# Four output tiles and one paired GpSimd loop in an adapter-plus-experts kernel

**Profiler page.** How to read it: one execution, slowest core, us unless ns; L and a number is a source line. 1 busy time by engine, 2 the same in 40 slices (tenths; PEclk the granted TensorE clock), 3 DMA queues, 4 the chain that set the end, 5 groups by cost and what they waited for, 6 DMA issues and landing times.

```text
span 473.0 us, 10705 instructions
## 1 busy us (share of the span) xinstructions
PE 418.7 (89%) x3096; PEld 384.2 (81%) x3096; DVE 303.0 (64%) x802; ACT 247.5 (52%) x593; POOL 221.9 (47%) x181
## 2 busy tenths in 40 slices
PE   3999999999999997769798989989989989889960
PEld 2999999999999996658697877878868878779840
DVE  2445879889788987915475664756746756655640
ACT  2445655455565367514556656556556656546450
POOL 0011211101201544155567767677667776676672
PEclk9999999999999999869899999999989999989995
DMA  7467676686776754368878878877778687797784
GB/s 247 174 213 219 199 246 218 209 245 228 231 205 202 247 144 97 73 141 184 168 138 145 156 129 157 154 126 156 117 148 146 136 166 120 152 143 136 134 154 64
DMA packets 37699, 78.85 MB, mean 167 GB/s; under 512 B 10256, under 2 KB 10640, under 8 KB 37024
## 3 DMA queue, kind: packets, MB, share of 16 engines
q0 software_dynamic: 16512, 39.64, 46.0%
q1 hardware_dynamic: 21152, 38.79, 26.3%
HBM read 50.90 MB, written 35.78 MB: 183 GB/s over the span
## 4 chain that ended last, share of the span: by engine, by line
PE 42%; DMA 28%; issue 10%; DVE 10%; ACT 3%; POOL 2%; SPq 1%; POOLq 1%; ACTq 0%; DVEq 0%
PE ps_xc L1134 20%; DMA rows<-xc_rows,gather_ix 15%; DMA out<-y_out,scatter_ix 10%; PE ps_rows L1242 3%; PE ps_y L1126 2%; PE ps_y L1127 2%; PE ps_y L1128 2%; ACT y_out L615 2%; DVE row_hot L807 2%; PE ps_lora L1126 2%; DMA bias_col<-in_base_bT 2%; PE ps_lora L1127 1%; PE ps_lora L1128 1%; POOL out L424 1%; DVE y_raw L1009 1%
## 5 line engine op out<-in xcount | busy, mean ns | idle before, releaser
L424 POOL DMA_INDIRECT out<-y_out,scatter_ix x70 | 114.4, 1635 | 59.2 <-ACT y_out L615 26.5
L416 POOL DMA_INDIRECT rows<-xc_rows,gather_ix x76 | 77.7, 1023 | 44.3 <-issue 20.8
L1126 PE MATMUL ps_hid<-g_hi,w_hi 128*128 128x256 f32 x288 | 81.7, 284 | 0.6 <-DVE g_lo L994 0.6
L1127 PE MATMUL ps_hid<-g_lo,w_hi 128*128 128x256 f32 x288 | 81.5, 283 | 0.0
L1128 PE MATMUL ps_hid<-g_hi,w_lo 128*128 128x256 f32 x288 | 81.5, 283 | 0.0
L1242 PE MATMUL ps_rows<-ident,rows 128*128 128x128 f32 x296 | 45.4, 287 | 23.8 <-DMA rows<-xc_rows,gather_ix 22.8
L1126 PE MATMUL ps_y<-w_hi,h_hi 128*128 128x512 f32 x144 | 62.6, 435 | 2.8 <-DVE h_lo L1001 2.1
L1009 DVE TENSOR_TENSOR y_raw<-ps_y,b_sb 128x512 f32<-128x512 f32 x72 | 49.6, 690 | 16.3 <-PE ps_y L1128 16.1
L1242 PEld LDWEIGHTS ps_rows<-ident,rows 128*128 128x128 f32 x296 | 32.2, 143 | 33.9 <-issue 25.5
L1127 PE MATMUL ps_y<-w_lo,h_hi 128*128 128x512 f32 x144 | 59.6, 414 | 0.0
L1128 PE MATMUL ps_y<-w_hi,h_lo 128*128 128x512 f32 x144 | 59.3, 412 | 0.0
(11 more groups left out here) (149 smaller groups left out, 826.5 us busy)
## 6 DMA issues: line engine op xcount, KB each, us to landing
x_in<-in_xT SPq DMA_DIRECT2D x32, 256.0 KB, 4.3
w_raw<-in_weights SPq DMA_DIRECT2D x16, 512.0 KB, 4.6
xc_rows<-xc SPq DMA_DIRECT2D x32, 256.0 KB, 2.3
out<-in_x SPq DMA_DIRECT2D x30, 256.0 KB, 3.9
b_sb<-in_b SPq DMA_DIRECT2D x8, 256.0 KB, 4.7
rows<-xc_rows,gather_ix POOLq DMA_INDIRECT x76, 4.3
out<-y_out,scatter_ix POOLq DMA_INDIRECT x70, 5.0
base_nat<-in_base_w SPq DMA_DIRECT2D x1, 1024.0 KB, 5.1
```

The source lines that it names most:

```text
L416: pool.indirect_dma_start(rows[a][:], None, xc_rows[0:EARLY_BATCHES * TB * P, :] if early else xc_rows, bass.IndirectOffsetOnAxis(ap=gathe ...
L424: pool.indirect_dma_start(out, bass.IndirectOffsetOnAxis(ap=ix[a][:, 0:1], axis=0), y[a][:], None, compute_op=ALU.add).then_inc(scattered[ ...
L1126: pe.matmul(dst, sta[0], mov[0], start=start, stop=False)
L1127: pe.matmul(dst, sta[0], mov[1], start=False, stop=False)
```

**Timings so far.**

| what | value |
|---|---|
| time, median of 3 runs | 475.51 us (470.89 to 476.62) |
| the profiled execution, its own time | 474.85 us |
| its span in the trace | 473.0 us |
| TensorE busy | 418.7 us, 89% |
| VectorE busy | 303.0 us, 64% |
| ScalarE busy | 247.5 us, 52% |
| GpSimd busy | 221.9 us, 47% |
| gathers, scatters from y_out | 76 and 70 |

**Computes.**

```python
# _L0_cond_ref
out = jnp.einsum('btc,oc->bto', x, W_base) + b_base
h = jnp.einsum('btc,erc->bter', x, As)
lora = jnp.einsum('bter,eor,be->bto', h, Bs, w)
return out + lora * SCALING
# _L0_ffn_ref, on that output
cos_scores = jnp.einsum('bsd,ed->bse', x_norm, c_norm)
route_scores = jnp.einsum('bsd,ed->bse', x, w_route)
gates = _top_k_softmax(cos_scores + route_scores, TOP_K)      # TOP_K = 2
h = jax.nn.gelu(jnp.einsum('bsd,edh->bseh', x, w1) + b1, approximate=False)
expert_out = jnp.einsum('bseh,ehd->bsed', h, w2) + b2
out = jnp.einsum('bse,bsed->bsd', gates, expert_out)
# and the whole: x + _L0_ffn_ref(_L0_cond_ref(x, ...), ...)
```

**Change tried.** The output tiles and scatter indices become four, chosen by the group's parity. ScalarE waits for the scatter two groups back, and GpSimd itself waits, ahead of a scatter, until the one of the group before with the same a has landed. GpSimd runs one loop over pairs of groups in place of a loop for each expert; so that the pairs come out even, an expert gets one more group where the sum is odd. Expert 0 has at least five groups, the last expert at least four. Groups 3 and 4 of expert 0 are gathered from its own list; the lists of the other experts are made after group 4 has been transposed. The last group stands outside the loops: down(g - 1) comes ahead of up(g), and no gather runs past the last group.

```diff
+        scatter_ix = sb(ctx, "scatter_ix", [P, 4], I32)
-        y_out = [sb(two, f"y_out{a}", [P, D], F32) for a in range(2)]
+        y_out = sb(two, "y_out", [P, 4 * D], F32)
...
-        def later_groups(eng, stage):
+        def later_groups(eng, stage, last_stage):
...
-                with eng.Fori(first + 2 if e else EARLY, last) as g:
+                with eng.Fori(first + 2 if e else EARLY + 1, last - 1 if e == E - 1 else last) as g:
                     stage(g, e, 2)
                 first = last
-            return first
+            last_stage(last - 1, E - 1)
+            return last
...
-            def scatter(g, a, ix=scatter_ix, y=y_out):
+            def scatter(g, a, odd_group):
+
+                slot = 2 * odd_group + a
+                pool.wait_ge(scattered[a], 16 * (g + 1))
                 pool.wait_ge(scatter_ix_done, 2 * g + a + 1)
                 wait_before(pool, (early_listed, 1), y_scaled, 2 * g + a + 3)
...
+            for a in range(2):
+                scatter(1, a, 1)
+            for a in range(2):
                 gather(4, a)
-            for a in range(2):
-                scatter(1, a)
-
-            def stage(g, e, place):
-                for a in range(2):
-                    gather(g + 2, a)
-                if place == 1:
-                    scattered_before(g - 1)
-                for a in range(2):
-                    scatter(g - 1, a)
...
+            for a in range(2):
+                scatter(2, a, 0)
+            for a in range(2):
+                gather(5, a)
+
+            pool.wait_ge(starts_step, 1)
+            last_pair = pool.value_load(pairs[0:1, 0:1], min_val=0, max_val=LIST // 4 * E - 2) + 1
+            with pool.Fori(2, last_pair) as i:
+                for odd_group in range(2):
+                    for a in range(2):
+                        gather(2 * i + 2 + odd_group, a)
+                    for a in range(2):
+                        scatter(2 * i - 1 + odd_group, a, 1 - odd_group)
+            for g, odd_group in ((2 * last_pair - 1, 1), (2 * last_pair, 0), (2 * last_pair + 1, 1)):
+                for a in range(2):
+                    scatter(g, a, odd_group)
...
+            def scale(g, a, first=False):
+
+                slot = g % 2 * 2 + a
                 act.wait_ge(y_biased, 2 * g + a + 3)
-                act.wait_ge(scattered[a], 16 * (g + 1))
+                wait(act, scattered[a], 16 * g)
+                if first and a == 0:
+                    act.wait_ge(scattered[1], 16 * (g + 1))
...
+            act.activation(gelu_ready[:], b1_sb[:, 0:1], ACT.Gelu)
...
+            step(vec.tensor_tensor(tiles_i[:], tiles_i[:], fewest[:], ALU.max))
+            step(vec.tensor_scalar(odd[:], tiles_i[:], 1, None, ALU.bitwise_and))
+            sums_to(odd_to[:], odd[:])
+            ...
+            step(vec.tensor_tensor(tiles_i[:], tiles_i[:], one_more[:], ALU.add))
+            sums_to(starts_f[:], tiles_i[:])
...
 # TensorE
+            for a in range(2):
+                down(2, a, 0)
+
+            up(3, 0)
+            for a in range(2):
+                turn_rows(4, a)
             make_lists(B - 1, range(1, E))
...
+            def last_stage(g, e):
+                for a in range(2):
+                    down(g - 1, a, e)
+                up(g, e)
```

More of the change, by code:

```diff
@@ L103, in adaln_moe @@
         gate_now = sb(ctx, "gate_now", [P, 2], F32)
-        scatter_ix = [sb(ctx, f"scatter_ix{a}", [P, 1], I32) for a in range(2)]
+        scatter_ix = sb(ctx, "scatter_ix", [P, 4], I32)
+        fewest = sb(ctx, "fewest", [P, E], I32)
+        odd = sb(ctx, "odd", [P, E], I32)
+        odd_to = sb(ctx, "odd_to", [P, E], F32)
+        odd_i = sb(ctx, "odd_i", [P, 1], I32)
+        odd_f = sb(ctx, "odd_f", [P, 1], F32)
+        one_more = sb(ctx, "one_more", [P, E], F32)
+        pairs = sb(ctx, "pairs", [P, 1], I32)
+        gelu_ready = sb(ctx, "gelu_ready", [P, 1], F32)
         early_from = sb(ctx, "early_from", [P, 1], F32)
@@ L172, in adaln_moe @@
         y_raw = [sb(two, f"y_raw{a}", [P, D], F32) for a in range(2)]
-        y_out = [sb(two, f"y_out{a}", [P, D], F32) for a in range(2)]
+        y_out = sb(two, "y_out", [P, 4 * D], F32)
         b2_sb = sb(two, "b2_sb", [P, E, D], F32)
-        sb(two, "to_routing", [P, 160], F32)
-        y_last = [sb(two, f"y_last{a}", [P, D], F32) for a in range(2)]
-        last_scatter_ix = [sb(two, f"last_scatter_ix{a}", [P, 1], I32) for a in range(2)]
         ps_hid = ps(two, "ps_hid", [P, FC, D])
@@ L265, in adaln_moe @@
         ROUTE, GATE, SLOT = 6, 4, 5
-        SETUP_STEPS = 18
+        SETUP_STEPS = 21
         block = ctx.enter_context(nc.Block())
@@ L418, in gather @@
                     .then_inc(gathered[a], 16)
-            def scatter(g, a, ix=scatter_ix, y=y_out):
+            def scatter(g, a, odd_group):
+                slot = 2 * odd_group + a
+                pool.wait_ge(scattered[a], 16 * (g + 1))
                 pool.wait_ge(scatter_ix_done, 2 * g + a + 1)
                 wait_before(pool, (early_listed, 1), y_scaled, 2 * g + a + 3)
-                pool.indirect_dma_start(out, bass.IndirectOffsetOnAxis(ap=ix[a][:, 0:1], axis=0),
-                                        y[a][:], None, compute_op=ALU.add).then_inc(scattered[a], 16)
-            def scattered_before(g):
-                for a in range(2):
-                    pool.wait_ge(scattered[a], 16 * (g + 1))
+                pool.indirect_dma_start(out, bass.IndirectOffsetOnAxis(ap=scatter_ix[:, slot:slot + 1], axis=0),
+                                        y_out[:, slot * D:(slot + 1) * D], None, compute_op=ALU.add)\
+                    .then_inc(scattered[a], 16)
             def batch(b, before, last):
@@ L462, in _ @@
             for a in range(2):
-                scatter(0, a)
+                scatter(0, a, 0)
             for i in range(2):
@@ L470, in _ @@
             for a in range(2):
+                scatter(1, a, 1)
+            for a in range(2):
                 gather(4, a)
             for a in range(2):
-                scatter(1, a)
-            def stage(g, e, place):
-                for a in range(2):
-                    gather(g + 2, a)
-                if place == 1:
-                    scattered_before(g - 1)
-                for a in range(2):
-                    scatter(g - 1, a)
-            g = later_groups(pool, stage)
+                scatter(2, a, 0)
[10 more added lines that the diff above has]
+            for g, odd_group in ((2 * last_pair - 1, 1), (2 * last_pair, 0), (2 * last_pair + 1, 1)):
+                for a in range(2):
+                    scatter(g, a, odd_group)
             for a in range(2):
-                scatter(g - 1, a, last_scatter_ix, y_last)
-            scattered_before(g)
-            for a in range(2):
-                pool.wait_ge(gathered[a], 16 * (g + 2))
+                pool.wait_ge(scattered[a], 16 * (2 * last_pair + 3))
+                pool.wait_ge(gathered[a], 16 * (2 * last_pair + 2))
         @block.scalar
@@ L553, in _ @@
                     act.activation(b_hi[:], b_sb[:], ACT.Copy).then_inc(b_hi_done, 1)
-            act.wait_ge(setup_step, 10)
+            act.wait_ge(setup_step, 13)
             lora_high(0, 0, 0)
@@ L608, in hidden_high @@
                     .then_inc(h_hi_done, 1)
-            def scale(g, a):
+            def scale(g, a, first=False):
+                slot = g % 2 * 2 + a
                 act.wait_ge(y_biased, 2 * g + a + 3)
-                act.wait_ge(scattered[a], 16 * (g + 1))
-                act.activation(scatter_ix[a][:], lists[:, bass.ds(2 * g + a, 1)], ACT.Copy).then_inc(scatter_ix_done, 1)
-                act.activation(y_out[a][:], y_raw[a][:], ACT.Identity, scale=gate_now[:, a:a + 1])\
+                wait(act, scattered[a], 16 * g)
+                if first and a == 0:
+                    act.wait_ge(scattered[1], 16 * (g + 1))
+                act.activation(scatter_ix[:, bass.ds(slot, 1)], lists[:, bass.ds(2 * g + a, 1)], ACT.Copy).then_inc(scatter_ix_done, 1)
+                act.activation(y_out[:, bass.ds(slot * D, D)], y_raw[a][:], ACT.Identity, scale=gate_now[:, a:a + 1])\
                     .then_inc(y_scaled, 1)
@@ L641, in _ @@
                 weights_high(NT - 2 + t, TB - 2 + t, B - 1)
-            for t in range(TB):
-                col_times_token(B - 1, t, slice(1, E))
             for a in range(2):
@@ L648, in _ @@
                 gelu(2, f, 0)
+            for t in range(TB):
+                col_times_token(B - 1, t, slice(1, E))
+            for a in range(2):
+                hidden_high(2, a)
             for a in range(2):
                 gathered_high(3, a)
-            for a in range(2):
-                hidden_high(2, a)
             def stage(g, e, place):
@@ L662, in stage @@
                     hidden_high(g, a)
+                    scale(g - 1, a, e and place == 1)
+            def last_stage(g, e):
+                for a in range(2):
                     scale(g - 1, a)
```

(78 more changed lines are left out.)

**After the run.** The kernel now needs 2.3% more time.

The changed kernel took 486.22 us (482.59 to 489.37, 4 runs) against 475.04 us for the kernel before: ratio 1.0234, 95% interval 1.0186 to 1.0282. It is slower, by 2.3%. The profiled execution has a span of 487.5 us against 473.0, with the same 36 groups. It is the slowest of the four runs of the changed kernel (489.37 us), so the two profiles lie 14.5 us apart where the medians lie 11.2 us apart.

The account below looks back on a forecast made before the run. From about 240 us TensorE was taken as nearly the bound, busy about 18.5 of every 20 us. 475.5 us less 8 (groups 6, tail about 2, start none) gave 467.5 us, between 457 and 476.

Parts of the forecast that it names:

- Four tiles take the landing off ScalarE: Groups between 240 and 455 us: ScalarE no longer waits for landed scatters, about 0.2 us per group, 31 groups, 6 us gained.
- 6.9 us for a group: From about 240 us on, a group of 256 slots was said to cost the core roughly 6.9 us.
- GpSimd's waits for landed scatters hold the gathers: GpSimd's loop: these waits hold the gathers behind them and lists come later, giving 481 us; chance of slower 0.07.
- The start: Gather 4 no longer waits for the lists, but gather 5 does: no gain, plus or minus 3 us.
- The group count stays: Whole kernel: number of groups unchanged, as the first late weight conversion, at 233.40 us, follows five groups of expert 0.
- The tail: End of the kernel: dummy gathers go and the second last group's scatters leave earlier, a gain of about 2 us.

**Why the prediction was wrong.**

The main cause of the slowdown (ratio 1.0234 to the kernel before) is one wait, which the prediction left out. Before two experts may add into the same output rows, the old expert's last scatter must have landed. The kernel before lets GpSimd wait for that, behind a tile already scaled; the changed one lets ScalarE wait for it, ahead of the scaling and with ScalarE's other work queued behind. Putting only this wait behind the scaling, in the changed kernel, brought the ratio down to 1.0052; making only this move in the kernel before raised its time to a ratio of 1.0168. Call a boundary the time of an expert's first two groups, from the start of the first one's y_raw to that of the y_raw two groups on: at experts 1 to 6 the kernel before took 94.2 us for the six, the changed kernel 105.5, the changed kernel with the wait behind the scaling 98.2, and the kernel before with the wait moved 106.3.

The boundary at group 10, the first group of expert 2, shows the mechanism. In the kernel before (timeline):

```profile
271.44 1.58 POOL L424 DMA_INDIRECT out<-y_out,scatter_ix  x1 [0.30 <-PE ps_rows L1242]
...
274.43 0.71 ACT L615 ACTIVATE y_out<-y_raw,gate_now 128x512 f32<-128x512 f32 x1
...
276.86 0.20 ACT L614 ACTIVATE scatter_ix<-lists 128x1 int32 x1 [1.41 <-DMA out<-y_out,scatter_ix]
...
277.74 1.62 POOL L424 DMA_INDIRECT out<-y_out,scatter_ix  x1 [2.11 <-ACT y_out L615]
```

In the changed kernel (timeline):

```profile
276.89 1.58 POOL L432 DMA_INDIRECT out<-y_out,scatter_ix  x1 [0.30 <-issue]
...
279.71 0.69 DVE L1038 TENSOR_TENSOR y_raw<-ps_y,b_sb 128x512 f32<-128x512 f32 x1
...
282.59 0.20 ACT L625 ACTIVATE scatter_ix<-lists  x1 [2.46 <-DMA out<-y_out,scatter_ix]
282.70 0.72 ACT L626 ACTIVATE y_out<-y_raw,gate_now 128x512 f32 x1
...
284.23 2.05 POOL L432 DMA_INDIRECT out<-y_out,scatter_ix  x1 [3.16 <-ACT scatter_ix L625]
```

Before, the tile is scaled at 274.43 and the scatter starts at 277.74, 6.3 us after the old expert's last one (271.44); that tile's scaling, by ScalarE, had been done since 275.14, and the wait was for the landing, which ends ScalarE's own wait for the second tile at 276.86. After, the tile lies ready at 280.4 but is scaled at 282.70, and the interval is 7.3 us. At the boundaries of groups 14, 18, 23 and 28 it is 0.7 to 1.7 us longer than before as well. The gather behind these scatters moves with them, and TensorE waits for it.

The clock is lower there too: after TensorE's wait the matmuls into ps_y, 512 columns each, take 0.43 us at first and 0.23 us later, the two levels of the granted clock. The Trainium skill, page "TensorE: Matmul & The Clock Gate", section "What's actually happening", names them as 1.2 and 2.4 GHz. The trace agrees with the lower one (512 columns in 0.43 us) and nearly with the upper one (0.23 us). Of ten windows of 20 us from 240 to 440 us, the clock is at 0.93 or lower in two of the kernel before, in three with the wait alone moved there, in five of the changed kernel, in two with the wait behind the scaling, and in none of a kernel without the boundary wait (which left half of the output out of its result). Adding up what the clock lacks of 1.00 in these windows, times 20 us, gives at most 9.0 us of TensorE's time lost in the changed kernel and 3.6 us in the kernel before, as an estimate. Two windows of the changed kernel, the second of them with this boundary (PE busy and count first; before the last two numbers, DMA share and GB/s, stands the clock as PEclk, third from the end):

```profile
260.00:280.00 20.00, 18.44 (x124) 16.32 (x124) 12.29 (x36) 12.03 (x28) 15.02 (x11) 1.00 0.77 130
280.00:300.00 20.00, 17.02 (x103) 14.85 (x102) 10.24 (x30) 9.78 (x25) 11.92 (x10) 0.91 0.74 143
```

The prediction, point by point:

- "Four tiles take the landing off ScalarE", for 0.2 us per group and 6 us in all: this step failed, the gain was nothing. The 16 groups between 5 and 33 away from boundaries took 113.5 us before and 114.6 after; and with the landing waits put back on ScalarE, in the changed kernel, the groups from 5 to 33 took 220.4 us against 220.1. ScalarE's wait of 39.4 us in all for landings was real, but little hung on it, since another ring is as long. GpSimd's rows of the kernel before (timeline):

```profile
252.00 1.01 POOL L416 DMA_INDIRECT rows<-xc_rows,gather_ix  x1 [0.43 <-PE ps_rows L1242]
...
262.17 1.62 POOL L424 DMA_INDIRECT out<-y_out,scatter_ix  x1 [0.47 <-issue]
264.40 1.58 POOL L424 DMA_INDIRECT out<-y_out,scatter_ix  x1 [0.60 <-issue]
266.34 1.01 POOL L416 DMA_INDIRECT rows<-xc_rows,gather_ix  x1 [0.36 <-issue]
```

  A gather (252.00) lands and its rows are transposed; behind that, in TensorE's order, runs down for the group two earlier; that group's tiles are scaled and scattered (262.17, 264.40), and the gather two groups on (266.34) comes behind those scatters: 14.3 us for two groups, where two groups away from boundaries take 14.2 (113.5 / 8). The change leaves every link of it. But TensorE itself is as close: between 251 and 267 us it waits for a gather for only 0.3 us. Which of the two sets the pace there is not shown; no run shortened either. The prediction also took 6.9 us for a group, with 31 groups from 240 to 455 us; groups 6 to 34 are 28 periods in 208.9 us, 7.5 each with the boundaries.
- The boundary wait was not priced at all: this is the step that made the kernel slower. The diff showed the move, as two lines in ScalarE's scale and as lines taken out of GpSimd's stage; the six boundaries became 11.3 us longer, of 14.5 us between the two profiled executions.
- "GpSimd's waits for landed scatters hold the gathers", given as the strongest way to be slower, was the wrong mechanism for that side: those waits are 6.4 us in all, and putting them back on ScalarE made the kernel slower still (ratio 1.0392).
- The start, up to the first group of expert 1, at no gain, plus or minus 3 us: it came out at the edge of that. From the y_raw of group 0 to that of group 5 it took 55.7 to 58.4 us in the four kernels with the new order and 55.2 and 52.8 in the two with the old one, so the new order costs some 3 us there (means 57.2 and 54.0). That the cause is the lists of the other experts, which land 9.9 us later, was read from the traces and not tried alone.
- The group count stays: right, 72 tiles (36 groups) before and after.
- The tail, a gain of about 2 us from scatters that leave earlier: from group 33 to the end it took 27.1 us before and 26.6 after, so 0.5. The last scatters, which no longer queue behind one another, wait for landings instead.

Of the changed kernel's deficit of 2.3%, 1.8% goes away when the one wait is put behind the scaling. What stays, 0.5% (ratio 1.0013 to 1.0092), was not isolated: in the profile of that kernel the start is 3.2 us and the six boundaries, where ScalarE still waits, are 4.0 us longer than before.

**What to carry to other kernels.**

A wait costs by what stands behind it in its engine's order, so put it on the last instruction that needs it: scale first, and wait for the landing only ahead of the scatter. Here the same wait, moved ahead of the scaling, cost 1.7% by itself. The wait itself can't be dropped: the Trainium skill, page "DMA: Bandwidth & Descriptors", section "Rules for kernel authors", says that an accumulating transfer reads its destination and writes it later, and that another write to the same bytes which lands in between is lost. No run here shows that, since each keeps the order or the tensors apart. A large total in the list of waits, even one on the chain, is no gain until the ring that remains without it is shown to be shorter.

**What the runs showed that was not expected.**

In the kernel without the boundary wait, TensorE's clock stayed at 1.00 in all ten windows from 240 to 440 us, and its longest wait for a gather there was 1.3 us; the kernel before, with two windows at 0.91, had waits of up to 2.3 us there, and the changed kernel, with five at 0.91 to 0.93, of up to 3.1 us. This fits a wait that costs a second time, as slower matmuls behind it; no run changed the waits and the clock apart. Whether the landing waits stand on GpSimd or on ScalarE made no difference over groups 5 to 33 (220.1 against 220.4 us), yet behind the start of group 33 the kernel with them on ScalarE took 4.4 us longer: there two of these waits stand ahead of the last group's gelu.
